# Another order for the first slabs of layer 0 and for the edges of attention in a two-layer transformer kernel

## What was changed

Slab 3's LayerNorm is moved ahead of slab 2's first products: its statistics are summed after the second tile of b1, VectorE does its subtractions and scalings between the evictions of b1, and ScalarE makes the normalised chunks of slabs 2 and 3 one after the other and only then evicts a2 and a3. Slab 0's remaining normalised chunks and additions to X go between the multiplications of the weight halves. The first tile of a0 waits for its weights half by half, and the scales of halves 8 to 11 are multiplied after it. Slab 1's additions come earlier, and its evictions wait for them in two steps. Small activations load a function table ahead of its use.

Between the projections and attention, the first two pieces of feed-forward work of layer 1 (one tile) are put ahead of the last two column sums, and VectorE's computation of the bound is split into parts that stand between the evictions of the first tiles. At the end, the weights of the last four projection tiles change places: two of them go to the space of the first f2 weight buffer (WX) and are loaded once tile f2(3, 6) is done, the other two after the first two projection tiles of slab 3 are done. The last eight loads of x1 are spread over the stores of slab 2's projection, where they were issued all at once.

```diff
--- before.py
+++ after.py
...
@@ -162,6 +162,7 @@
     c.W2B = at("W2B", 8192, BF16, RW + 16 * KB)
     c.WR = at("WR", 4096, BF16, RW)
     c.BR = at("BR", 8192, FP8, RW + 8 * KB)
+    c.WX = at("WX", 2048, BF16, RW + 8 * KB)
     c.AO = at("AO", 8192, BF16, RW + 16 * KB)
     c.QI = at("QI", 2048, I32, RS)
     c.SC = at("SC", 2048, F32, RS + 8 * KB)
...
@@ -311,6 +312,18 @@
 def ao(c, s, p):
     o = 1024 * p + W * (s % 2)
     return c.AO[:, o:o + W]
+
+
+A_SLOTS = [a % 4 for a in range(156)] + [4, 5, 0, 1]
+
+
+def a_turn(a):
+    return A_SLOTS[:a + 1].count(A_SLOTS[a])
+
+
+def a_weights(c, a):
+    b = A_SLOTS[a]
+    return c.WR[:, 1024 * b:1024 * (b + 1)] if b < 4 else c.WX[:, 1024 * (b - 4):1024 * (b - 3)]
 
 
 def x_out(c, k):
@@ -395,7 +408,7 @@
 
 
 def half_bank(n):
-    return ([0, 1, 2, 3, 6, 7, 0, 1] + [6, 7, 4, 5] * 2 + [4, 5, 6, 7] * 4)[n]
+    return ([0, 1, 2, 3, 6, 7, 2, 3] + [6, 7, 4, 5] * 2 + [4, 5, 6, 7] * 4)[n]
 
 
 def tt(c, i):
@@ -500,11 +513,6 @@
                 e.wait_ge(c.sSP[s], 16)
             for i in range(4):
                 load_x1(i)
-        if x == ("pj", 2, 0):
-
-            e.wait_ge(c.sNM, 24)
-            for i in range(24, 32):
-                load_x1(i)
         if x[0] == "f2":
             if nb < 32:
                 e.wait_ge(c.sFT, n + 1)
@@ -514,6 +522,11 @@
             store(k, n)
             if 2 <= k < 22:
                 load_x1(k + 2)
+            if k == 16:
+
+                e.wait_ge(c.sNM, 24)
+            if 16 <= k < 24:
+                load_x1(k + 8)
             k += 1
     for i in range(4):
         e.wait_ge(c.sOU[i], 16 * 6)
@@ -589,17 +602,24 @@
 
     def load_a(a):
         i = a_order[a]
-        e.dma_start(out=c.WR[:, 1024 * (a % 4):1024 * (a % 4 + 1)],
-                    in_=c.wa[128 * i:128 * (i + 1), :]).then_inc(c.sR[a % 4], 16)
+        e.dma_start(out=a_weights(c, a), in_=c.wa[128 * i:128 * (i + 1), :]).then_inc(c.sR[A_SLOTS[a]], 16)
 
     for a in range(4):
         load_a(a)
     na = 4
     for n, x in enumerate(order):
-        if x[0] != "f2" and na < len(a_order):
+        if x == ("f2", 3, 6):
+
+            e.wait_ge(c.sFT, n + 1)
+            load_a(156)
+            load_a(157)
+        if x[0] != "f2" and na < 156:
             e.wait_ge(c.sFT, n + 1)
             load_a(na)
             na += 1
+        if x[0] == "pj" and x[1] == 3 and x[2] < 2:
+            e.wait_ge(c.sFT, n + 1)
+            load_a(158 + x[2])
 
 
 
@@ -630,7 +650,7 @@
         if n == 0:
             e.wait_ge(c.sSS, 5)
             e.wait_ge(c.sSL, 1)
-        before = {6: 1, 7: 2, 8: 5, 9: 6, 12: 9, 13: 10, 14: 11, 15: 12, 16: 15, 17: 16}
+        before = {6: 3, 7: 4, 8: 5, 9: 6, 12: 9, 13: 10, 14: 11, 15: 12, 16: 15, 17: 16}
         if n >= 20:
             e.wait_ge(c.sDH, n - 3)
         elif n in before:
@@ -667,17 +687,22 @@
         for fo in range(NCH):
             i = at_run("a", j, s) + fo
             free_bank(i)
-            if j == 0 and s == 0 and fo in (0, 4):
-                e.wait_ge(c.sDH, 8 + 2 * fo)
+            if j == 0 and s == 0 and fo == 4:
+                e.wait_ge(c.sDH, 16)
             for g in range(NCH):
                 if j == 0 and fo == 0:
                     e.wait_ge(c.sHA, 8 * s + g + 1)
+                    if s == 0:
+                        e.wait_ge(c.sDH, g + 1)
                 mm = e.matmul(bank(c, i % 4), c.W1B[:, 1024 * g + 128 * fo:1024 * g + 128 * (fo + 1)],
                               hs(c, s, g, 1), start=(g == 0), stop=(g == NCH - 1))
             mm.then_inc(c.sMT, 1)
             if j in (1, 2) and fo % 4 == 3:
                 a0_unit(8 * (j - 1) + 2 * s + fo // 4)
             if j == 0 and s == 0:
+                if fo == 0:
+                    for n in range(8, 12):
+                        scale(n)
                 if fo in (1, 2):
                     scale(10 + 2 * fo)
                     scale(11 + 2 * fo)
@@ -686,8 +711,6 @@
             if j == 0 and s == 1:
                 scale(16 + 2 * fo)
                 scale(17 + 2 * fo)
-            if j == 0 and s == 2 and fo == 0:
-                stats(3)
 
     def second_half(j, s):
         e.wait_ge(c.sEA, 32 * j + 8 * s + 8)
@@ -704,6 +727,8 @@
             mm.then_inc(c.sMT, 1)
             if j == 0 and s == 0 and d == 4:
                 stats(2)
+            if j == 0 and s == 1 and d == 1:
+                stats(3)
             if j == 3 and s >= 1 and d == 2:
                 stats(4 + s - 1)
 
@@ -711,8 +736,8 @@
     for n in range(6):
         scale(n)
     stats(0)
-    for n in range(6, 12):
-        scale(n)
+    scale(6)
+    scale(7)
     for j in range(NJ):
         for kind, s in runs(j):
             if kind == "a":
@@ -774,9 +799,8 @@
                 norms(2 * s - 1, 0, 4)
             if t == 17:
                 norms(2 * s, 0, 4)
-            if s == 3 and t == 21:
+            if s == 3 and t == 20:
                 norms(7, 0, 2)
-    norms(7, 2, 4)
 
 
     gr, pre, per, post, order = c.plan
@@ -790,13 +814,13 @@
             if n >= 2:
                 e.wait_ge(c.sFE, n - 1)
             else:
-                e.wait_ge(c.sNR, 30)
+                e.wait_ge(c.sNR, 29 + n)
         if kind == "f2":
             b = cnt["b"]
             if q == 0:
                 e.wait_ge(c.sB[b % 2], 16 * (b // 2 + 1))
-                if i == 0:
-                    e.wait_ge(c.sFE, n)
+            if i == 0:
+                e.wait_ge(c.sFE, order.index(("f1", s, 4 * q + 3)) + 1)
             for g in range(4 * q, 4 * q + 4):
                 mm = e.matmul(pb, c.BR[:, 4096 * (b % 2) + 128 * g:4096 * (b % 2) + 128 * (g + 1)],
                               c.Y1[:, W * g:W * (g + 1)], start=(g == 0), stop=(g == 31))
@@ -807,13 +831,13 @@
             return
         a = cnt["a"]
         if q == 0:
-            e.wait_ge(c.sR[a % 4], 16 * (a // 4 + 1))
+            e.wait_ge(c.sR[A_SLOTS[a]], 16 * a_turn(a))
             if kind == "pj" and i == 0:
                 e.wait_ge(c.sNM, 8 * (s + 1))
+        wt = a_weights(c, a)
         for g in range(4 * q, 4 * q + 4):
             rhs = hs(c, s, g, 1) if kind == "f1" else ao(c, s, g)
-            mm = e.matmul(pb, c.WR[:, 1024 * (a % 4) + 128 * g:1024 * (a % 4) + 128 * (g + 1)],
-                          rhs, start=(g == 0), stop=(g == NCH - 1))
+            mm = e.matmul(pb, wt[:, 128 * g:128 * (g + 1)], rhs, start=(g == 0), stop=(g == NCH - 1))
         if q == 1:
             mm.then_inc(c.sFT, 1)
             cnt["a"] += 1
@@ -853,7 +877,10 @@
                               start=(kb == 0), stop=(kb == 4 * s + 3))
         mm.then_inc(c.sPV, 1)
 
-    for x in pre:
+    for x in pre[:2]:
+        work(x)
+    norms(7, 2, 4)
+    for x in pre[2:]:
         work(x)
     e.wait_ge(c.sVO, 2)
     for t in range(len(gr)):
@@ -904,6 +931,10 @@
         if i >= 2:
             e.wait_ge(c.sUD, 4 * (i - 1))
         e.activation(out=a, in_=bank(c, ln_banks(i)[0]), func=AF.Square).then_inc(c.sLA, 1)
+        if i == 1:
+            table(AF.Exp)
+        if i == 2:
+            cast_x(3)
         e.wait_ge(c.sD1, i + 1)
         e.activation(out=rr, in_=a, func=AF.Ln, scale=1.0 + EPS, bias=con(c, c.KE2)).then_inc(c.sLA, 1)
         e.wait_ge(c.sLA, la(i, 2))
@@ -929,6 +960,10 @@
         e.activation(out=a, in_=a, func=AF.Ln, bias=con(c, c.KEPS)).then_inc(c.sLA, 1)
         e.wait_ge(c.sLA, la(i, 2))
         e.activation(out=rs, in_=a, func=AF.Exp, scale=-0.5).then_inc(c.sLA, 1)
+
+    def table(func):
+
+        e.activation(out=c.NBX[:, 0:1], in_=con(c, c.GAM), func=func)
 
     def ln_h(i, g):
         e.wait_ge(c.sUD, 4 * i + g // 2 + 1)
@@ -954,32 +989,26 @@
         ev(0, 0, fo)
     ln_a(1)
     ln_rs(1)
-    for k in range(4):
-        ln_h(1, 2 * k)
-        ln_h(1, 2 * k + 1)
-        ev(0, 0, 4 + k)
+    table(AF.Silu)
+    ev(0, 0, 4)
+    for g in range(NCH):
+        ln_h(1, g)
+    for fo in range(5, 8):
+        ev(0, 0, fo)
     for fo in range(NCH):
         ev(0, 1, fo)
     cast_x(2)
     ln_sq(2)
     ln_sq(3)
-    ln_a(2)
-    ln_rs(2)
-    for g in range(NCH):
-        ln_h(2, g)
-    cast_x(3)
-    for fo in range(3):
-        ev(0, 2, fo)
-    ln_a(3)
-    ln_rs(3)
-    for fo in range(3, 5):
-        ev(0, 2, fo)
-    for g in range(NCH):
-        ln_h(3, g)
-        if g in (1, 4, 6):
-            ev(0, 2, 5 + (1, 4, 6).index(g))
-    for fo in range(NCH):
-        ev(0, 3, fo)
+    for i in (2, 3):
+        ln_a(i)
+        ln_rs(i)
+        for g in range(NCH):
+            ln_h(i, g)
+    table(AF.Silu)
+    for s in (2, 3):
+        for fo in range(NCH):
+            ev(0, s, fo)
     for j in range(1, NJ):
         for s in range(NS):
             for fo in range(NCH):
@@ -1152,50 +1181,46 @@
     def ln0_add(i, k):
         o = 1024 * k
         e.wait_ge(c.sXN, 8 * i + 2 * k + 2)
-        if i == 1:
-            e.wait_ge(c.sED, [10, 12, 14, 15][k])
```

(133 more changed lines are left out.)

## The program it belongs to

```python
def _L0_attn_ref(x, w_qkv, w_o):            # N_HEADS = 1
    ...
    attention = jax.nn.softmax(attn_logits, axis=1)     # over the one head
    values = jnp.einsum('bhqk,bhkd->bhqd', attention, v)
    ...
    return jnp.einsum('bsf,of->bso', values, w_o)

def _L0_ffn_ref(x, ln_gamma, ln_beta, fc1_q, fc1_scales, fc1_bias, fc2_q, fc2_scales, fc2_bias):
    residual = x
    h = (x - mu) * jax.lax.rsqrt(var + EPS) * ln_gamma + ln_beta
    y = jax.nn.silu(h.reshape(-1, H) @ _dequant(fc1_q, fc1_scales, G) + fc1_bias)
    z = y @ _dequant(fc2_q, fc2_scales, G) + fc2_bias
    return residual + 0.5 * z.reshape(residual.shape)

def _L1_attn_ref(x, w_qkv, w_proj, b_proj):  # 16 heads of 64, causal softmax
    ...
    return out @ w_proj.T + b_proj

def _L1_ffn_ref(x, w1, b1, w2, b2):
    h = jax.nn.relu(jnp.einsum('bsd,hd->bsh', x, w1) + b1)
    hq = float_quantize(h, 4, 3)             # w2 likewise; b2 to 5, 10
    out = jnp.einsum('bsh,dh->bsd', hq, wq) + bq
    return float_quantize(out, 5, 10)

    xn = _layernorm(x, axis=-1)
    x = x + _L0_attn_ref(xn, ...) + _L0_ffn_ref(xn, ...)
    xn = _layernorm(x, axis=-1)
    x = x + _L1_attn_ref(xn, ...) + _L1_ffn_ref(xn, ...)
```

## Where the time went without the edit

| | us |
|---|---|
| median of three timed runs | 1456.72 (1456.57 to 1457.02) |
| the profiled execution | 1459.18 |
| its span on the slowest core (core 3) | 1457.6 |
| spans of the eight cores | 1440.0 to 1457.6 |
| mean granted clock of TensorE, by core | 0.982 to 0.988 |
| TensorE busy, slowest core | 1388.1 (95%) |
| VectorE busy | 638.3 (44%) |
| ScalarE busy | 582.0 (40%) |
| GpSimd busy | 152.8 (10%) |

### Its profile

One profiled execution on the slowest core, in us unless ns is written; L12 is line 12 of the kernel. 1 busy time (PEld: TensorE's weight loads), 2 busy tenths in 40 slices (PEclk: granted clock), 3 DMA queues, 4 the chain that ended last, 5 costly groups with the idle time before them and its releaser, 6 DMA issues.

```text
span 1457.6 us, 19493 instructions; the slowest of 8 cores (1440.0 to 1457.6 us)
## 1 busy us (share of the span) xinstructions
PE 1388.1 (95%) x6752; PEld 588.4 (40%) x6752; DVE 638.3 (44%) x977; ACT 582.0 (40%) x637; POOL 152.8 (10%) x241
## 2 busy tenths in 40 slices
PE   4898979999999999999899999999999999799998
PEld 1343434444444444444343444344434344243343
DVE  7586730640643596333566225442153311243214
ACT  4666123023013333333256454545444444344441
POOL 0000000000000003550022001220012200022000
PEclk8899989999999999999999999999999999899999
DMA  9410795745732536760377127871188711687314
GB/s 266 143 58 1 217 278 151 235 125 150 224 123 59 153 95 185 261 224 8 73 105 112 46 87 156 146 103 45 58 168 145 102 49 59 159 158 104 72 44 101
DMA packets 64477, 183.89 MB, mean 126 GB/s; under 512 B 7408, under 2 KB 7536, under 8 KB 60800
## 3 DMA queue, kind: packets, MB, share of 16 engines
q0 software_dynamic: 29792, 73.41, 28.2%
q1 hardware_dynamic: 34592, 109.24, 23.4%
HBM read 214.08 MB, written 20.97 MB: 161 GB/s over the span
## 4 chain that ended last, share of the span: by engine, by line
PE 87%; DMA 4%; DVE 3%; ACT 2%; issue 2%; SPq 1%; DVEq 0%; ACTq 0%; POOLq 0%
PE PS L815 16%; PE PS L801 15%; PE PS L675 14%; PE PS L702 13%; PE PS L852 9%; PE PS L770 8%; PE PS L833 5%; PE PS L764 4%; DMA XO<-x1sp 2%; PE PS L622 1%; DMA SC<-fc1s 1%; PE PS L625 1%; DMA X<-x 1%; PE PS L744 1%; ACT H L935 1%
## 5 line engine op out<-in xcount | busy, mean ns | idle before, releaser
L1058 ACT ACTIVATE PT<-PS,NBP 128x2048 bf16<-128x2048 f32 x96 | 188.6, 1965 | 213.5 <-PE PS L833 206.9
L675 PE MATMUL PS<-H,W1B 128*128 128x512 bf16 x1024 | 238.2, 390 | 23.9 <-ACT Y L941 9.3
L815 PE MATMUL PS<-H,WR 128*128 128x512 bf16 x1024 | 236.7, 379 | 4.6 <-DVE Y L1377 3.7
L801 PE MATMUL PS<-Y,BR 128*128 128x512 fp8e4 x1024 | 233.4, 379 | 3.0 <-DVE Y L1377 3.0
L702 PE MATMUL PS<-Y,W2B 128*128 128x512 bf16 x1024 | 223.3, 380 | 2.7 <-DVE X L1217 2.7
L941 ACT ACTIVATE Y<-PS,CO 128x512 bf16<-128x512 f32 x128 | 87.5, 687 | 277.0 <-PE PS L675 277.0
L675 PEld LDWEIGHTS PS<-H,W1B 128*128 128x128 bf16 x1024 | 100.6, 99 | 153.3 <-issue 42.8
L592 POOL DMA_DIRECT2D WR<-wa x160 | 84.5, 528 | 705.5 <-PE PS L815 650.9
L1064 ACT ACTIVATE PT<-PS,NBP 128x1024 bf16<-128x1024 f32 (+3 forms) x128 | 94.6, 790 | 146.5 <-PE PS L833 146.5
L702 PEld LDWEIGHTS PS<-Y,W2B 128*128 128x128 bf16 x1024 | 100.0, 98 | 123.4 <-issue 3.4
L815 PEld LDWEIGHTS PS<-H,WR 128*128 128x128 bf16 x1024 | 98.8, 98 | 121.9 <-issue 9.3
(11 more groups left out here) (109 smaller groups left out, 1014.5 us busy)
## 6 DMA issues: line engine op xcount, KB each, us to landing
WR<-wa POOLq DMA_DIRECT2D x160, 256.0 KB, 5.0
ZI<-w2l POOLq DMA_DIRECT2D x16, 1024.0 KB, 7.5
BR<-w SPq DMA_DIRECT2D x32, 512.0 KB, 3.2
x1sp<-X SPq DMA_DIRECT2D x4, 2048.0 KB, 6.5
XO<-x1sp SPq DMA_DIRECT2D x32, 256.0 KB, 6.4
out<-XO SPq DMA_DIRECT2D x32, 256.0 KB, 5.7
TI<-fc1q SPq DMA_DIRECT2D x12, 512.0 KB, 8.6
TT<-fc1s SPq DMA_DIRECT2D x12, 512.0 KB, 12.1
```

The source lines that it names most:

```text
L675: mm = e.matmul(bank(c, i % 4), c.W1B[:, 1024 * g + 128 * fo:1024 * g + 128 * (fo + 1)], hs(c, s, g, 1), start=(g == 0), stop=(g == NCH - 1))
L801: mm = e.matmul(pb, c.BR[:, 4096 * (b % 2) + 128 * g:4096 * (b % 2) + 128 * (g + 1)], c.Y1[:, W * g:W * (g + 1)], start=(g == 0), stop=(g ...
L815: mm = e.matmul(pb, c.WR[:, 1024 * (a % 4) + 128 * g:1024 * (a % 4) + 128 * (g + 1)], rhs, start=(g == 0), stop=(g == NCH - 1))
L1058: e.activation(out=c.PT[:, 2048 * (t % 2):2048 * (t % 2 + 1)], in_=c.PS[:, 0:2048], func=AF.Exp, scale=0.125, bias=c.NBP[:, p:p + 1]).then ...
```

## A guess before measuring

The prediction took TensorE to bound the kernel, with gains only where it waits or runs below full clock. Block 0, into attention and the end summed as 5 + 3.5 + 2.5 = 11 us less: 1446 us, range 1439 to 1453.

## Measured

The edit saved 2.2% of the run time.

The changed kernel takes 1423.83 us (median of four runs, 1423.55 to 1425.27), the kernel before 1456.72 us. The ratio is 0.9776 with a 95% interval of 0.9759 to 0.9793: 33 us less, three times the 11 us that were forecast, and outside the range.

What follows compares the result with a forecast made beforehand.

Steps and rivals of the forecast that it cites:

- the three terms of the sum: Block 0 of layer 0, 5 us less; into attention, 3.5 us less; end of the kernel, 2.5 us less.
- Block 0, forecast 5 us less: Layer 0's block 0: earlier b0 evictions, LayerNorm wait mostly returning ahead of a2, weight wait only moved; 5 us less as a whole.
- three steps: Block 0: b0's evictions 4 to 6 us sooner; slab 3's LayerNorm wait largely returns; block 1's 8.8 us weight wait stays.
- slab 3's LayerNorm give back most of what it won: Block 0, 120 to 140 us: wait goes, but about 10 us of VectorE between b1's evictions returns much ahead of a2.
- Slab 0's additions were forecast to bring b0's evictions forward: Block 0, before b0's first eviction: additions move into gaps between weight halves, so b0's evictions start some 4 to 6 us sooner.
- the wait of 8.8 us for block 1's weights stays and only moves forward: Ahead of block 1: loading starts earlier with slab 3's additions, but TensorE's 8.8 us wait stays and only moves forward.
- Into attention, forecast 3.5 us less: Between projections and attention: waits for VectorE's evictions, 3.7 us, and part of the gap for the last maxima go; 3.5 us less.
- the end, forecast 2.5 less: Last projection tiles: last weight load issued two tiles earlier, 3.5 us, and then nearly hidden; 2.5 us less.
- the bad side: Block 0: LayerNorm 3 costs its whole 10 us, loading starts no earlier, clock sags; about 1461 us, chance of slower 0.07.

## Looking back

### Why the prediction was wrong

The direction and two of the three terms of the sum were right, the sum was a third of the measured gain. The main cause of the 33 us is layer 0's block 0: with the layer 0 part of the change alone the kernel took 1439.6 us where the kernel before took 1458.7 us beside it, ratio 0.9873, which is 18.5 of the 33 us. The second cause lies in attention and was not in the forecast at all: with the last eight loads of x1 issued at once again, and all else changed, the kernel took 1430.8 us, 5 us more. (Where a kernel is set against the changed one, the difference in us is that of their ratios to the kernel before, which was measured beside each.)

**Block 0, forecast 5 us less; measured 15.4 us at block 1's start on the median core and 20.6 us on the slowest.** The term was made of three steps, and each failed.

- The start of a1, slab 1's first product, was not priced. It needs slab 1's normalised chunks, which were done at 61.2 us on core 3 before and at 56.2 us on core 6 after; a1's first tile was done at 62.0 and 56.9 us. The chain before, start, us, what:

```profile
43.95 0.92 DVE TS L1133
45.09 2.35 DVE TS L1133 x2
47.44 0.61 DVE LN L1099
...
48.11 1.28 ACT L908
49.41 0.73 ACT LN L908
```

and after:

```profile
43.65 0.93 DVE TS L1162
44.78 0.70 DVE LN L1128
...
45.56 0.73 ACT LN L939
```

Three orders changed here. VectorE did three subtractions ahead of the small operation on the variance (LN) that ScalarE waits for, and now does one: 2.4 us earlier. ScalarE loaded its function table behind that operation (1.28 us), and now loads it while it waits: 1.2 us. ScalarE put three Silu evictions between the chunks, and now puts one ahead of them and makes the eight in one go: 1.2 us less from its Ln to the last chunk, with a load of Silu's table inside both times. The Trainium skill, "ScalarE: Activation LUTs", section "What ACT_TABLE_LOAD costs", gives about 1283 ns for a table load, and the trace agrees with its 1.28 us; of the 1380 ns of drain that the page adds to each switch this chain shows nothing, the next operation starts 0.02 us behind the load. The rest of a1 took 0.9 us less, and its products ended 6.0 us earlier (5.5 us on the median core). These times are read from the two traces and were not isolated by a run; the 5.5 us make, with 3.3 us for slab 0's additions and 2.3 us for slab 3's LayerNorm, each measured by putting it back alone, 11.1 of the 11.9 us by which the median core gets through a3 earlier.

- I let slab 3's LayerNorm give back most of what it won, because 10 us of VectorE's work go between b1's evictions. It did come back as waits, but small ones: TensorE stops for 0.5, 0.5, 0.9, 1.0 and 3.0 us between 101 and 122 us and runs at half clock for 3.4 us, where it stopped 4.9 and 0.9 us and ran at half clock for 6.8 us. A tile needs the eviction of the tile four before it, so a pause of VectorE of one or two operations between evictions costs TensorE less than its length. With slab 3's LayerNorm alone put back in its old place, the median core reached b2 2.3 us later, and the kernel took 1434.5 us, 8 us more than the changed one; block 1's weights were late again on four cores (stops of 4.9 to 9.5 us), and the slowest core began block 1 14.5 us later. Slab 0's additions were forecast to bring b0's evictions forward by 4 to 6 us; put back alone they cost these 6.6 us, and the products 3.3.

- I took it that the wait of 8.8 us for block 1's weights stays and only moves forward. It fell to 2.2 us on every core. The loads start when slab 2's and slab 3's additions are done: on core 3 before, these ended at 150.6 and 160.0 us and b2's first product started at 156.2; on core 6 after, they ended at 127.5 and 136.9 and b2 started at 144.0. With the loads alone held back to their old distance from the products, three cores stopped for 6.5 to 6.9 us again. The step failed at that distance: I shifted the loads and the products by the same amount, while the additions moved by 23 us and the products by 12. What the stop costs at the end is less sure: the kernel with the late loads took 1427.9 us, by the ratios 2.6 us more than the changed one, and the intervals overlap. The old distance does not make the stop on every core: before, three cores stopped for 2.2 or 2.3 us only.

**Into attention, forecast 3.5 us less, measured 3.0 (3.2 on the median core); the end, forecast 2.5 less, measured 2.6 (2.3 on the median core).** Both terms were read from the chain and came out near; no run took either back alone.

**Attention, forecast nothing; measured 6.1 us on the median core and 7.5 on the slowest.** The diff holds two changes to it, and I passed over both. One spreads eight loads of x1 over the stores of the projection. Core 3's waits of TensorE before held the row that tells of it, a stop of 7.1 us put down to VectorE's eviction, and its chain what the eviction waited for (start, us, what):

```profile
PE PS L815 <- DVE XO L1372: 9.1, 4, 7.1
```

```profile
1247.58 0.45 SPq L476
1248.02 0.04 issue
1248.06 0.52 SPq L476
1248.58 0.04 issue
1248.62 0.50 SPq L476
...
1249.85 17.63 DMA XO<-x1sp
```

The load for the next projection tile is issued behind eight others and takes 17.63 us, where the median of these loads is 6.4. TensorE runs dry for 7.09 us, and then has half its clock (stretches of core 3 before):

```profile
1250.00:1262.30 12.30, 10.45 (x50) 3.91 (x48) 2.85 (x4) 4.97 (x3) 2.12 (x4) 1.00 1.01 233
1264.90:1274.90 10.00, 5.47 (x15) 1.60 (x16) 2.80 (x4) 1.97 (x1) 0.00 (x0) 0.50 0.49 129
```

The Trainium skill, "DMA: Bandwidth & Descriptors", section "Queues, rings and completion order", says that SyncE has one row of rings, one ring on each of the 16 DMA engines, and in "Two DMAs through the same engine are not ordered" that within one queue of one engine descriptors start in order. The row agrees: a load of 256 KB that was issued behind eight others, 2 MB, took 17.63 us. Before, cores 0, 3, 4 and 6 stopped for 5.7 to 7.1 us there, with the eight loads at once in the changed kernel four cores for 5.3 to 6.4, in the changed kernel no core for more than 2.6. Why only some cores stop was not tested.

The other change is a wait of TensorE's. The first tile of each group of f2 products waited for the eviction of every feed-forward tile issued before it; now it waits only for those that it reads. Before, each of the eight cores had three stops of 1.0 us there, all within attention; in the changed kernel no core has one. These 3.0 us are read from the traces and no run took this line back alone; the kernel with the layer 0 part alone, which lacks it, has the three stops on each core. They fit the kernel with the eight loads at once, where they are gone too: its median core takes 688.3 us from the first to the last exponential, before 691.3, in the changed kernel 685.8. With 18.5 us of layer 0, 3.0 into attention, 5.2 for the loads, 3.0 for these waits and 2.6 at the end, some 32 of the 33 us are accounted for.

**The metric is the slowest core.** Two of the costs, the late weights of block 1 and the eight loads at once, hit some cores and not others, and the slowest core before had both: 8.8 and 7.1 us. The slowest core gained 33.9 us and the median of the cores 27.1; of the 6.8 us between them 4.6 lie between b2 and block 1 and 1.4 in attention. I summed over the core that the page shows and took no such term.

**The clock.** TensorE's clock fell to 0.5 of full, 1.2 GHz, for 3.4 to 10.2 us behind the stops of 4.4, 2.7, 4.9, 8.8 and 7.1 us of the slowest core before; behind its stops of 2.6 us and less after 200 us it stayed at 2.4 GHz. I counted stops and named the clock only on the bad side. From b0 to the end of a3 TensorE worked at half clock for 9.1 us on core 3 before and for 2.8 us on core 6 after; half of the difference, 3.2 us, is an estimate of what the clock gave back there. Fillers did not buy that: with three stops of block 0 filled with products that nobody reads, and a few ahead of block 1, the old kernel ran 1.9 us faster, and the clock stayed up only in b0.

### What to carry to other kernels

Where transfers are released by one engine and their data used by another, ask how far each of the two moves: what counts is the distance between them. The stop shrank here from up to 8.8 us to 2.2 us when the release moved 23 us and the use 12, and came back on three of eight cores when the release alone was held back. Where a chain runs through two engines, look at what the first does ahead of the one operation that the second waits for: two subtractions moved behind it made it 2.4 us earlier here. Read every line of a diff that changes when transfers are issued against the longest wait of the page, also where that wait is put down to an engine that merely evicts, and never queue loads for later ahead of one that is due. On several cores, look at the waits that only some cores have: they are cheap to overlook and set the slowest core.

### What the runs showed of the hardware

- The same burst of loads stopped some cores and not others: with the eight loads of x1 at once the eight cores stopped for 2.2, 5.5, 6.4, 4.1, 2.5, 5.3, 2.2 and 5.9 us at the same place.
- A stop of 2.7 us in b0 was enough for 3.4 us at half clock, and again when it was brought back alone; 11 idle products in its place kept the clock at full. The same stop does not always have the same effect. The 2.2 us ahead of block 1 in the changed kernel were followed by 3.4 us of half clock on cores 0, 2 and 4 and by full clock on the other five. The 2.6 us ahead of attention were followed by full clock on core 3 before, but by 3.4 us of half clock on the same core of the kernel with fillers. The 3.0 us in a2 were followed by half clock on all eight cores of the changed kernel, and by full clock on core 5 of the kernel with the late loads.
